# One block later, in two parts, in turn: re-ordered waits in an alignment kernel

## The chip, the cores and the metric

The kernel runs on one core of a Trainium2 chip. Its time is the device time in microseconds (us), the median of three runs. The engines are TensorE (PE; its weight loads are PEld), VectorE (DVE), ScalarE (ACT), GpSimd (POOL) and SyncE (SP), which issues the large transfers. They run their own instruction streams and meet at semaphores.

## The reference

A hidden state `x` (8 batches of 56 tokens, 128 features) passes four gated layers, each on a layer normalization of `x`. The change touches the first only: a dynamic time warping (DTW) of the 1500 context rows of a batch against its 56 normalized tokens.

```python
D = sqrt(max(aa + bb - 2 * a @ b.T, 0))             # distances, 1500 x 56
R[i, j] = D[i, j] + min(R[i-1, j], R[i, j-1], R[i-1, j-1])
# backtrack from the end: at each cell the smallest of diagonal, up, left
expanded[j] = sum of the context rows i that the path meets at token j
x = x + tanh(g_xattn[0]) * expanded
```

The other layers, in order: a product-key memory (8 heads, one of 8192 experts), a cross attention on the context (16 heads) and a mixture of 8 experts with two chosen.

## The kernel before

Every engine's work is written out by hand in one block of code per engine; the order in the code is the order on the engine, and `wait_ge` and `then_inc` are the only links between them.

**Start.** `centre(0)`, `mean_of(0)`, `variance_of(0)` and a root on ScalarE normalize all 448 tokens. The scaled tokens `xm2` are then the weights of the distance products.

**Distance pass.** The context is cut into 12 units (3 pieces of 500 rows by 4 pairs of batches). For unit `u` TensorE makes products and sums of squares (`dots`, L1282 and L1286; the two batches of a pair go to the two halves of the array's columns, h = 0 and 1), VectorE adds the norms (`d2_of`, L912), TensorE transposes the result (`turn`, L1297), and ScalarE takes the root (`dist_of`, L619) and squares a later unit (`squares`, L614). After each four units TensorE lays the distances of five columns out by lane (`lane_columns`, L1320), and ScalarE copies them (`lane_distances`, L633).

**Columns stage.** The 1500 rows of a batch lie as 15 lanes of 100, so the recurrence runs over 70 skewed columns ("steps"), each a minimum, a shuffle of the lanes' last element and a scan on VectorE (L1197, L1198, L1202). Five columns make a block, 14 blocks in all. For the way back each block k needs, in this order: inputs on VectorE (`jump_inputs`: what is left of what, and the rise), signs of the rises on ScalarE (`rise_signs`, L655), flags of rows not left on VectorE (`rows_not_left`, L1180), codes on TensorE in bank `ps[3]` (`jump_codes`, L1350 to L1353) and a scan on VectorE that turns codes into jump targets (`jump_targets`, L1185). Between them TensorE and ScalarE project the attention's keys: 32 pieces, each rounded to bfloat16 three times (`key_step`; ScalarE's first rounding is L642, the two others L648, TensorE's subtraction L1334), stored by SyncE (L413) out of a ring of four slots; the same queue loads four of the context's batches (L420).

**Hops.** 69 hops between VectorE (L1224) and TensorE (L1383) follow the targets backwards.

**Sums.** ScalarE makes path starts (L685), VectorE masks of them (L1249, 15 slabs of 100 rows for each pair of batches), and TensorE sums the rows (`sums`, L1410): for one batch of a pair all 15 slabs into partitions 0 to 55 of a bank, then for the other into 64 to 119.

```python
                for s in range(NS):
                    rows = nat[:, b, s, :] if b < RING else \
...
                    last = nc.tensor.matmul(ps[SUM_BANK[g]][64 * par:64 * par + NJ, 0:D],
                                            Pm[:, g % 2, s, par * NJ:(par + 1) * NJ], rows,
```

Of the kernel before, what the change touches and what calls it, by code (L numbers as in the profile page):

```python
# [17 lines left out]
P = 128  # L18
# [9 lines left out]
def build_gated_layers(nc, x_T, ctx_T, ctx_nat, g_xattn, g_ffn, w_q, keys, w_tab, Wq, bq, Wk, bk, Wv, bv, Wo, bo,  # L28
# [6 lines left out]
    C = 100  # L35
# [55 lines left out]
    LN_BANK = (0, 0, 7, 0, 3, 0, 3)  # L91
    TILES = (range(3), range(3, 4))
    assert CUT % NJ == 0

    with ExitStack() as ctx:
# [100 lines left out]
        pad0 = sb("pad0", [P, 1])  # L196

# [199 lines left out]

        R_slot = lambda k, n, lo, cnt: view(R[:, :], [[SLOT, n], [1, cnt]], k * SLOT + lo)
# [81 lines left out]
        def _(pool):  # L480
# [28 lines left out]
            pool.wait_ge(s_rise, NTB)  # L509
# [92 lines left out]
        def _(act):  # L602
# [21 lines left out]
            act.wait_ge(s_var, 1)  # L624
            act.wait_ge(s_mw, 1)
            nc.scalar.activation(rstd[:, :], ps[0][:, 0:TOK], ACT.Sqrt, bias=epsc[:, 0:1]).then_inc(s_std, 1)
# [24 lines left out]
            def rise_signs(k):  # L651
                act.wait_ge(s_rise, k + 1)
                if k >= 1:
                    act.wait_ge(s_nv, k)
                nc.scalar.activation(rises, rise[k % 2][:, :], ACT.Sign).then_inc(s_sgn, 1)  # L655

            for u in range(UN):
                dist_of(u)
                if u + SQ_RING < UN:
                    squares(u + SQ_RING)  # L660
                if u % PAIRS == 0 and u > 0:
                    lane_distances(u // PAIRS - 1)
                if u == 9:
                    rise_signs(0)
            lane_distances(2)
            act.wait_ge(s_wk, 16 * 4)
# [8 lines left out]
            rise_signs(NTB - 1)  # L675
            for n in range(NKP, NKP + 2):
                key_step(n)

# [32 lines left out]
            def deviation(k):  # L711
                lo, hi = LN_COLS[k]
                act.wait_ge(s_var, k + 1)
# [117 lines left out]
        def _(ve):  # L831
# [17 lines left out]
            nc.vector.memset(dist[:, NB * BS:NB * BS + P], BIG)  # L849
            link(nc.vector.memset(gate[:, :], 0.0))  # L850
# [18 lines left out]
            def centre(k):  # L869
                lo, hi = LN_COLS[k]  # L870
                ve.wait_ge(s_mean, k + 1)
# [3 lines left out]
            def scale(k):  # L875
                lo, hi = LN_COLS[k]
                ve.wait_ge(s_std, k + 1)
# [3 lines left out]
            centre(0)  # L881
# [9 lines left out]

            ve.wait_ge(s_std, 1)
            ve.wait_ge(s_xmz, 1)
            xn_b = xnT[:, :].rearrange("p (b j) -> p b j", j=NJ)
            for b0, b1 in ((0, 2), (2, NB)):
                lo, hi = b0 * NJ, b1 * NJ
                link(nc.vector.reciprocal(rstd[:, lo:hi], rstd[:, lo:hi]))
                link(nc.vector.tensor_tensor(xnT[:, lo:hi], xc[:, lo:hi], rstd[:, lo:hi], ALU.mult))
                nc.vector.tensor_scalar(xm2[:, b0:b1, 0:NJ], xn_b[:, b0:b1, :], -2.0, None, ALU.mult
                                        ).then_inc(s_xm, 1)  # L900
            nc.vector.tensor_tensor(xn2[:, :, 0:NJ], xn_b, xn_b, ALU.mult).then_inc(s_cen, 1)
            ve.wait_ge(s_bb, 1)
            nc.vector.tensor_copy(bbc[:, :], ps[1][:, 0:PAIRS]).then_inc(s_bbe, 1)
# [11 lines left out]
            for u in range(PAIRS + 1):  # L915
# [253 lines left out]
            def jump_inputs(k):  # L1169

                t = k * TB
                nc.vector.tensor_tensor(three(left[k % 2]), R_slot(t, TB, 1, C), R_slot(t, TB, 0, C), ALU.is_lt)
                nc.vector.tensor_tensor(three(rise[k % 2]), R_slot(t + 1, TB, 0, C),
                                        three(mring[:, (k % 2) * N_B:(k % 2 + 1) * N_B]), ALU.subtract
# [3 lines left out]

# [503 lines left out]
```

## Time and profile before

| what | us |
|---|---|
| median of the runs | 619.45 |
| the three runs | 618.71, 620.27, 619.45 |
| the profiled execution | 617.01 |
| its span, first to last instruction | 615.2 |
| TensorE busy | 450.4 (73%) |
| VectorE busy | 373.0 (61%) |
| ScalarE busy | 261.8 (43%) |

A busy share is a mean over stages with different limits. A row of the timeline names an engine's instruction, its line, its shape and, in square brackets, how long the engine stood before it and for whom. Each matmul in full precision shows as two instructions.

### The profile page before, as it was taken

The numbers are of one execution on the slowest core, as the hardware profiler recorded it, in microseconds if no ns is written. First come the engines' busy times: TensorE is split into PE (matmuls) and PEld (weight loads), VectorE is DVE, ScalarE is ACT, GpSimd is POOL, SyncE is SP. The second block draws the span as 40 slices with busy tenths as digits, with TensorE's granted clock in tenths as the row PEclk, the third lists the DMA queues.
The fourth block names the chain that finished last, engine by engine and source line by source line (L and its number), as shares of the span: only waits on it lengthen the run. The fifth ranks groups of instructions, "written<-read, shape, count | busy, mean of one in ns | idle before, by whom it ended". The sixth has DMA issues, their size and how long they took to land.

```text
span 615.2 us, 9679 instructions
## 1 busy us (share of the span) xinstructions
PE 450.4 (73%) x3777; PEld 269.3 (44%) x3777; DVE 373.0 (61%) x987; ACT 261.8 (43%) x447; POOL 86.3 (14%) x104
## 2 busy tenths in 40 slices
PE   3987667664422389656663678999998999959996
PEld 1333333332111289346551324665665656634442
DVE  7345866879666563493067586778778777152222
ACT  4443565656100084113231116655664665725442
POOL 1000000000100000677538000011011101100000
PEclk9988887879555569877585669999999999969998
DMA  8300255532433000042229700337525634000000
GB/s 298 121 2 0 68 158 154 162 111 88 118 108 80 0 2 1 14 84 84 75 72 221 158 0 1 77 78 152 122 63 120 152 93 184 2 2 0 0 1 15
DMA packets 35933, 49.83 MB, mean 81 GB/s; under 512 B 9296, under 2 KB 25744, under 8 KB 35888
## 3 DMA queue, kind: packets, MB, share of 16 engines
q1 hardware_dynamic: 34064, 45.55, 28.3%
q0 software_dynamic: 1536, 3.67, 2.1%
q8 instruction: 30, 0.49, 0.3%
q14 instruction: 15, 0.12, 0.1%
q10 hardware_dynamic: 288, 0.00, 0.0%
HBM read 39.76 MB, written 9.45 MB: 80 GB/s over the span
## 4 chain that ended last, share of the span: by engine, by line
PE 53%; DVE 26%; issue 6%; ACT 6%; DMA 5%; SPq 1%; another core or an unknown queue 1%; POOL 0%; DVEq 0%; ACTq 0%
DVE mx L1023 8%; PE banks L1544 8%; PE banks L1520 7%; DVE work L1224 5%; PE banks L1410 5%; PE banks L1468 4%; PE banks L1614 4%; PE banks L1622 4%; PE banks L1572 3%; DMA key_parts<-arena 3%; PE banks L1383 2%; PE banks L1489 2%; PE banks L1282 2%; PE banks L1286 2%; DVE arena L1202 2%
## 5 line engine op out<-in xcount | busy, mean ns | idle before, releaser
L1023 DVE TENSOR_REDUCE mx<-banks 112x1 f32<-112x500 f32 x192 | 118.8, 673 | 36.1 <-PE banks L1520 36.1
L789 ACT ACTIVATE arena<-banks 128x896 f32<-128x896 f32 x96 | 87.9, 917 | 62.6 <-PE banks L1572 61.2
L1520 PE MATMUL banks<-ctxT,arena 128*112 128x500 bf16 x144 | 58.4, 415 | 10.2 <-DVE mx L1023 8.3
L1544 PE MATMUL banks<-arena 128*32 128x112 f32 (+1 forms) x1536 | 57.0, 265 | 0.9 <-ACT arena L789 0.9
L1572 PE MATMUL banks<-arena,ctxT 128*128 128x112 bf16 (+1 forms) x576 | 47.2, 213 | 0.7 <-issue 0.7
L1468 PE MATMUL banks<-work,ctxT 128*128 128x128 f32 x192 | 34.6, 357 | 16.3 <-issue 10.6
L1572 PEld LDWEIGHTS banks<-arena,ctxT 128*128 128x128 bf16 (+1 forms) x576 | 38.9, 103 | 15.6 <-issue 4.5
L685 ACT ACTIVATE work<-work,rowc 100x112 f32<-100x112 f32 x60 | 17.2, 379 | 58.8 <-DVE work L1240 54.5
L1544 PEld LDWEIGHTS banks<-arena 128*32 128x32 f32 (+1 forms) x1536 | 33.6, 109 | 17.7 <-issue 12.4
L1224 DVE SCALAR_TENSOR_TENSOR work<-twice,banks,arena 128x202 f32<-128x202 f32 x68 | 29.5, 434 | 19.2 <-PE banks L1383 19.2
L1383 PE MATMUL banks<-acc,blk 128*128 128x1 f16 x69 | 12.8, 186 | 38.2 <-DVE work L1224 38.2
L1468 PEld LDWEIGHTS banks<-work,ctxT 128*128 128x128 f32 x192 | 32.2, 260 | 19.5 <-issue 11.6
L1202 DVE TENSOR_TENSOR_SCAN arena<-work,arena 128x100 f32<-128x100 f32 x70 | 29.8, 426 | 17.4 <-ACT work L633 15.1
L552 POOL DMA_INDIRECT arena<-in_w_tab,idx x32 | 33.7, 1052 | 10.5 <-issue 9.4
L1327 PE MATMUL banks<-ctxT,Wk_sb 128*128 128x375 f32 x64 | 32.0, 592 | 0.0
L1520 PEld LDWEIGHTS banks<-ctxT,arena 128*112 128x112 bf16 x144 | 18.5, 129 | 29.9 <-DVE mx L1023 20.9
L1614 PE MATMUL banks<-xnT,arena 128*128 128x448 f32 x64 | 31.6, 583 | 0.0
L804 ACT ACTIVATE arena<-banks,b1s 128x448 f32<-128x448 f32 x32 | 20.1, 632 | 26.5 <-PE banks L1614 26.5
L741 ACT ACTIVATE arena<-banks 128x512 f32<-128x512 f32 (+2 forms) x32 | 14.7, 487 | 35.0 <-PE banks L1468 15.9
L1622 PE MATMUL banks<-arena 128*128 128x448 f32 x64 | 29.2, 541 | 0.0
L1410 PE MATMUL banks<-arena 100*56 100x128 f32 x240 | 27.9, 293 | 1.6 <-DVE arena L1249 1.6
L1410 PEld LDWEIGHTS banks<-arena 100*56 100x56 f32 x240 | 27.1, 142 | 2.0 <-DVE arena L1249 1.8
(252 smaller groups left out, 734.1 us busy)
## 6 DMA issues: line engine op xcount, KB each, us to landing
ctxT<-key_parts SPq DMA_DIRECT2D x36, 375.0 KB, 7.8
key_parts<-arena SPq DMA_DIRECT2D x24, 281.2 KB, 2.9
ctxT<-in_ctx_T SPq DMA_DIRECT2D x12, 500.0 KB, 8.8
arena<-in_ctx_nat SPq DMA_DIRECT2D x8, 750.0 KB
arena<-key_parts SPq DMA_DIRECT2D x12, 375.0 KB, 12.0
key_parts<-work SPq DMA_DIRECT2D x8, 281.2 KB, 3.0
arena<-in_L_ffn_W SPq DMA_DIRECT2D x1, 2048.0 KB, 8.8
arena<-in_L_ffn_w_q SPq DMA_DIRECT2D x1, 512.0 KB, 5.8
```

What stands on the lines that cost most here:

```text
L552: nc.gpsimd.indirect_dma_start(out=gath[:, t, h, :], out_offset=None, in_=w_tab[:, :], in_offset=bass.IndirectOffsetOnAxis(ap=idx[:, c:c + ...
L789: nc.scalar.activation(Pt[0:rows, g % 2, :].rearrange("p (a n) -> p a n", a=2), banks[0:rows, 2 + 2 * (g % 2):4 + 2 * (g % 2), 0:HQ // 2], ...
L1023: nc.vector.tensor_reduce(mx3[:, b % 2, u // NPIECE, u % NPIECE:u % NPIECE + 1], ps[k % (6 if b == 0 else 2)][0:2 * NJ, 0:PIECE], AX_X, AL ...
L1202: nc.vector.tensor_tensor_scan(view(R, [[1, C]], (t + 1) * SLOT + 1), m, d, R[:, (t + 1) * SLOT:(t + 1) * SLOT + 1], ALU.min, ALU.add).the ...
L1224: nc.vector.scalar_tensor_tensor(out=hit_at.rearrange("p (c k) -> p c k", k=2), in0=twice[:, :].rearrange("p (c k) -> p c k", k=2), scalar ...
L1410: last = nc.tensor.matmul(ps[SUM_BANK[g]][64 * par:64 * par + NJ, 0:D], Pm[:, g % 2, s, par * NJ:(par + 1) * NJ], rows, start=(s == 0), st ...
L1468: last = nc.tensor.matmul(ps[4 + n % 2][0:rows, k * D:(k + 1) * D], ctxT[:, b * NI + c * P:b * NI + c * P + rows], Wv_sb, start=True, stop ...
L1520: nc.tensor.matmul(ps[k % ring][0:2 * NJ, 0:PIECE], QP[:, u // NPIECE, b, :], KP[b % 3][:, u // NPIECE, (u % NPIECE) * PIECE:(u % NPIECE + ...
L1544: last = nc.tensor.matmul(ps[6 + b % 2][q:q + 32, o:o + 2 * NJ], vals[0:rows, v0:v0 + 32], Pt[0:rows, g % 2, 2 * t * NJ:2 * (t + 1) * NJ], ...
L1572: last = nc.tensor.matmul(bank[0:rows, o:o + 2 * NJ], KP[b % 3][:, m, c * P:c * P + rows], QP[:, m, b, :], start=True, stop=True)
L1614: nc.tensor.matmul(ps[5 + i % 2][:, 0:TOK], W1s[:, e, c * P:(c + 1) * P], xnT[:, :], start=True, stop=True).then_inc(s_h, 1)
L1622: nc.tensor.matmul(ps[7 if e % 2 else 0][:, 0:TOK], W2s[:, i, :], hT[:, i % 4, :], start=(c == 0), stop=(c == FC - 1)).then_inc(s_yu, 1)
```

## The change

- **First normalization in two parts.** Mean, centring, variance, root and scaling run for the first two batches (112 tokens) and for the other six (336), in two banks. On VectorE the centring moves ahead of the small set-up operations, and the constants for later stages behind the scaling.
- **Distance pass.** Six squared distances stand ahead of the columns instead of five, and the others at other columns (`D2_AT`). `lane_columns` moves behind the next unit's `dots` and `turn`; ScalarE's `lane_distances` moves ahead of that unit's root.
- **Flags one block later.** `rows_not_left` of block k stands behind the first column of block k+2 (it was behind the fourth of block k+1), `rise_signs` behind the first key step of a chunk, `jump_codes` one chunk later, in two banks in turn.
- **Last block in two parts.** Block 13 becomes four columns and one (`CODES`), so that the four columns' inputs come ahead of the last column.
- **Sums of a pair in turn.** The two batches of a pair alternate slab by slab.
- **Tanh of the gates** moves from ScalarE's start to behind its keys, with a root behind it.

```diff
+    PAIR_COLS = ((0, 2 * NJ), (2 * NJ, TOK))
+    CODES = [(k * TB, TB) for k in range(NTB - 1)] + [(STEPS - TB, TB - 1), (STEPS - 1, 1)]
+    NCODES = len(CODES)
...
-            act.wait_ge(s_small, 32)
-            nc.scalar.activation(gt[:, :], g4[:, :], ACT.Tanh).then_inc(s_gate, 1)
...
-            nc.scalar.activation(rstd[:, :], ps[0][:, 0:TOK], ACT.Sqrt, bias=epsc[:, 0:1]).then_inc(s_std, 1)
+            for i, (lo, hi) in enumerate(PAIR_COLS):
+                act.wait_ge(s_var, i + 1)
+                nc.scalar.activation(rstd[:, lo:hi], ps[i][:, lo:hi], ACT.Sqrt, bias=epsc[:, 0:1]).then_inc(s_std, 1)
...
             for u in range(UN):
+                if u % PAIRS == 1 and u > 1:
+                    lane_distances(u // PAIRS - 1)
                 dist_of(u)
                 if u + SQ_RING < UN:
                     squares(u + SQ_RING)
-                if u % PAIRS == 0 and u > 0:
-                    lane_distances(u // PAIRS - 1)
...
             for k in range(2, NTB):
-                rise_signs(k - 1)
                 for i in KEY_STEPS[k]:
                     key_step(i)
+                    if i == KEY_STEPS[k][0]:
+                        rise_signs(k - 1)
...
+            nc.scalar.activation(gt[:, :], g4[:, :], ACT.Tanh).then_inc(s_gate, 1)
+            nc.scalar.activation(warm[:, :], epsc[:, :], ACT.Sqrt)
...
-            for u in range(PAIRS + 1):
+            for u in range(PAIRS + 2):
                 d2_of(u)
...
-            D2_AT = {2: 5, 4: 6, 5: 7, 7: 9, 9: 10, 10: 11}
+            D2_AT = {1: (6,), 3: (7,), 5: (8, 9), 7: (10,), 8: (11,)}
...
+                if t % TB == 0 and t >= 2 * TB:
+                    rows_not_left(t // TB - 2)
                 if t % TB == 1 and t >= TB:
                     jump_inputs(t // TB - 1)
-                if t % TB == 3 and t >= TB:
-                    rows_not_left(t // TB - 1)
+                if t == STEPS - 2:
+                    rows_not_left(NTB - 2)
+                    ve.wait_ge(s_scan, t + 1)
+                    ve.wait_ge(s_code, NTB - 2)
+                    jump_inputs(NTB - 1)
...
                     if i == KEY_STEPS[k][0]:
-                        jump_codes(k - 1)
+                        jump_codes(k - 2)
...
+                for s in slabs:
+                    for par in range(2):
+                        b = 2 * g + par
```

How the order moves is shown at three places. First TensorE in the distance pass, around the first lane copy; L1297 (L1321 in the change) is `turn`, L1320 (L1347) `lane_columns`, L1282 and L1286 (L1306 and L1310) are `dots`. Before:

```order
L1297 MATMUL banks<-ident,arena 100x128 [waits distances_ready,squared_distances_ready]
L1297 MATMUL banks<-ident,arena 100x128 x4
L1320 MATMUL banks<-ident,arena 128x100 [waits distances_ready]
L1320 MATMUL banks<-ident,arena 128x100 x4
L1282 MATMUL banks<-ctxT,arena 64x500 [waits squared_distances_ready,context_piece_loaded5]
```

And in the change:

```order
L1306 MATMUL banks<-ctxT,arena 64x500 [waits squared_distances_ready,context_piece_loaded5]
L1306 MATMUL banks<-ctxT,arena 64x500
L1310 MATMUL banks<-arena,ones 64x500 [waits context_squared]
L1310 MATMUL banks<-arena,ones 64x500
L1321 MATMUL banks<-ident,arena 100x128 [waits distances_ready,squared_distances_ready]
L1321 MATMUL banks<-ident,arena 100x128 x4
L1347 MATMUL banks<-ident,arena 128x100 [waits distances_ready]
```

The lane copy, which waits for the roots of unit 3, now stands behind the products of unit 5 and the turn of unit 4.

Second VectorE at the end of the distance pass's first six units; L912 (L928) is `d2_of`, the three rows after it are one column. Before:

```order
L912 TENSOR_SCALAR arena<-banks,bbc 128x500 x5
L1197 TENSOR_TENSOR work<-arena 128x100
L1198 STREAM_SHUFFLE arena<-arena 128x1
L1202 SCALAR_TENSOR_TENSOR arena<-work,arena 128x100
L1197 TENSOR_TENSOR work<-arena 128x100
L1198 STREAM_SHUFFLE arena<-arena 128x1
L1202 SCALAR_TENSOR_TENSOR arena<-work,arena 128x100
L912 TENSOR_SCALAR arena<-banks,bbc 128x500
```

And in the change:

```order
L928 TENSOR_SCALAR arena<-banks,bbc 128x500 x6
L1214 TENSOR_TENSOR work<-arena 128x100
L1215 STREAM_SHUFFLE arena<-arena 128x1
L1219 SCALAR_TENSOR_TENSOR arena<-work,arena 128x100
L928 TENSOR_SCALAR arena<-banks,bbc 128x500
```

The sixth squared distance stands ahead of the first column, not behind the second, and the seventh behind the first.

Third VectorE at the end of the columns; L1172 and L1173 (L1188 and L1189) are `jump_inputs`, L1180 (L1197) `rows_not_left`, L1185 (L1204) `jump_targets`, L1202 (L1219) the last column's scan. Before:

```order
L1202 SCALAR_TENSOR_TENSOR arena<-work,arena 128x100 [waits dve_done]
L1185 SCALAR_TENSOR_TENSOR arena<-work,banks 128x505 [waits jump_codes_ready]
L1172 TENSOR_TENSOR work<-arena 128x500 [waits column_scanned]
L1173 TENSOR_TENSOR work<-arena,work 128x500
L1185 SCALAR_TENSOR_TENSOR arena<-work,banks 128x505 [waits jump_codes_ready]
L1180 TENSOR_TENSOR work<-work 128x500 [waits signs_of_rises_ready]
L1185 SCALAR_TENSOR_TENSOR arena<-work,banks 128x505 [waits jump_codes_ready]
```

And in the change:

```order
L1219 SCALAR_TENSOR_TENSOR arena<-work,arena 128x100 [waits dve_done]
L1204 SCALAR_TENSOR_TENSOR arena<-work,banks 128x505 [waits jump_codes_ready]
L1197 TENSOR_TENSOR work<-work 128x400 [waits signs_of_rises_ready,column_scanned]
L1188 TENSOR_TENSOR left_last<-arena 128x100
L1189 TENSOR_TENSOR work<-arena,work 128x100
L1204 SCALAR_TENSOR_TENSOR arena<-work,banks 128x505 [waits jump_codes_ready]
L1197 TENSOR_TENSOR work<-work,left_last 128x100 [waits signs_of_rises_ready]
L1204 SCALAR_TENSOR_TENSOR arena<-work,banks 128x404 [waits jump_codes_ready]
L1204 SCALAR_TENSOR_TENSOR arena<-work,banks 128x101 [waits jump_codes_ready]
```

Behind the last column the inputs of 500 elements have become inputs of 100; those of the other 400 stand ahead of it. The last block's flags and targets are two pieces each.

## Rows read from the trace of the kernel before

**Rows 1.** Stretches: busy us by engine (instructions), PEclk, DMA share, GB/s.
```profile
60.60:159.80 99.20, 65.56 (x223) 30.08 (x221) 77.85 (x291) 59.37 (x120) 1.90 (x6) 0.83 0.39 122
...
218.60:221.00 2.40, 2.37 (x11) 2.37 (x12) 1.04 (x4) 2.40 (x9) 0.00 (x0) 0.50 0.00 0
```

**Rows 2.** Timeline of the start: start us, us, engine, line, operation.
```profile
5.26 0.15 DVE L853 TENSOR_SCALAR lane_i<-pidx 128x1 int32<-128x1 int32 x1
...
7.34 1.28 ACT L626 ACT_TABLE_LOAD   x1
7.67 0.62 DVE L872 TENSOR_TENSOR xc<-xT,banks 128x448 f32<-128x448 f32 x1
...
10.90 0.63 ACT L626 ACTIVATE rstd<-banks,epsc 128x448 f32<-128x448 f32 x1 [2.28 <-PE banks L1270]
...
13.13 1.94 PE L1282 MATMUL banks<-ctxT,arena 128*64 128x500 f32 x4 [2.26 <-DVE arena L899]
```

**Rows 3.** Chain of waits in the distance pass: start us, us, what.
```profile
20.22 0.99 PE banks L1282 x4
21.21 0.84 PE banks L1286 x4
22.05 0.68 PE banks L1297 x5
...
57.60 1.26 ACT arena L619 x2
...
59.10 0.82 PE banks L1320 x5
```

**Rows 4.** Timeline late in the distance pass.
```profile
52.73 0.75 PE L1297 MATMUL banks<-ident,arena 128*100 128x128 f32 x5 [3.48 <-DVE arena L912]
...
60.63 0.43 DVE L1202 TENSOR_TENSOR_SCAN arena<-work,arena 128x100 f32<-128x100 f32 x1 [3.28 <-ACT work L633]
```

**Rows 5.** Waits up to 250 us: total us, times, longest.
```profile
DVE work L1180 <- ACT work L655: 16.9, 9, 3.5
...
PE banks L1350 <- DVE arena L1185: 13.0, 10, 1.8
ACT arena L642 <- DMA key_parts<-arena: 12.8, 7, 3.4
```

**Rows 6.** Timeline of the columns stage, ScalarE's and one of VectorE's.
```profile
68.70 0.58 ACT L642 ACTIVATE work<-banks,cols 128x375 bf16<-128x375 f32 x1 [2.43 <-PE banks L1327]
...
125.89 0.58 ACT L642 ACTIVATE arena<-banks,cols 128x375 bf16<-128x375 f32 x1 [1.52 <-DMA key_parts<-arena]
...
131.48 0.59 ACT L633 ACTIVATE work<-banks 128x500 f32<-128x500 f32 x1 [2.70 <-PE banks L1320]
...
132.61 0.42 DVE L1180 TENSOR_TENSOR work<-work 128x500 f16<-128x500 f16 x1 [1.74 <-ACT work L655]
```

**Rows 7.** Timeline of VectorE's jump-target scans, the last columns.
```profile
146.36 1.18 DVE L1185 TENSOR_TENSOR_SCAN arena<-work,banks 128x505 f16<-128x505 f32 x1
...
152.71 1.18 DVE L1185 TENSOR_TENSOR_SCAN arena<-work,banks 128x505 f16<-128x505 f32 x1
...
158.56 1.21 DVE L1185 TENSOR_TENSOR_SCAN arena<-work,banks 128x505 f16<-128x505 f32 x1 [1.54 <-PE banks L1353]
```

**Rows 8.** Timeline of the sums and of the starts of their masks.
```profile
218.63 15.12 PE L1410 MATMUL banks<-arena 100*56 100x128 f32 x120 [1.62 <-DVE arena L1249]
...
219.54 5.96 ACT L685 ACTIVATE work<-work,rowc 100x112 f32<-100x112 f32 x21
...
235.61 9.26 PE L1410 MATMUL banks<-arena 100*56 100x128 f32 x90
...
245.28 3.48 PE L1410 MATMUL banks<-arena 100*56 100x128 f32 x30
```

**Rows 9.** The sums' line: duration ns, min/median/max, first and last start.
```profile
L1410 PE MATMUL banks<-arena x240: 272/273/462, 218.6 to 248.5; 100*56 100x128 f32 x120
```

**Rows 10.** Chain of waits in the attention: the weighing of the values.
```profile
427.53 0.83 PE banks L1544 x16
```

More of the change, by code:

```diff
@@ L1368, in _ @@
             key_step(0)
-            jump_codes(0)
             lane_columns(3)
@@ L1374, in _ @@
                     if i == KEY_STEPS[k][0]:
-                        jump_codes(k - 1)
+                        jump_codes(k - 2)
                 if k + 2 < NTB:
                     lane_columns(k + 2)
-            jump_codes(NTB - 1)
+            for k in range(NTB - 2, NCODES):
+                jump_codes(k)
             key_step(NKP)
@@ L1400, in _, with sums @@
             last.then_inc(s_foldT, 1)
-            def sums(g, par):
-                b = 2 * g + par
-                if par == 0:
+            def sums(g, slabs):
+                if slabs[0] == 0:
                     pe.wait_ge(s_pm, NS * (g + 1))
-                pe.wait_ge(s_nat2[b], 16)
-                for s in range(NS):
-                    rows = nat[:, b, s, :] if b < RING else \
-                        dist[:, ((b - RING) * NS + s) * D:((b - RING) * NS + s + 1) * D]
-                    last = nc.tensor.matmul(ps[SUM_BANK[g]][64 * par:64 * par + NJ, 0:D],
-                                            Pm[:, g % 2, s, par * NJ:(par + 1) * NJ], rows,
-                                            start=(s == 0), stop=(s == NS - 1))
-                if par == 1:
+                    pe.wait_ge(s_nat2[2 * g], 16)
+                    pe.wait_ge(s_nat2[2 * g + 1], 16)
+                for s in slabs:
+                    for par in range(2):
+                        b = 2 * g + par
+                        rows = nat[:, b, s, :] if b < RING else \
+                            dist[:, ((b - RING) * NS + s) * D:((b - RING) * NS + s + 1) * D]
+                        last = nc.tensor.matmul(ps[SUM_BANK[g]][64 * par:64 * par + NJ, 0:D],
+                                                Pm[:, g % 2, s, par * NJ:(par + 1) * NJ], rows,
+                                                start=(s == 0), stop=(s == NS - 1), skip_group_check=True)
+                if slabs[-1] == NS - 1:
                     last.then_inc(s_ex, 1)
@@ L1431, in tokens @@
                 last.then_inc(s_xnk, 1)
-            sums(0, 0)
-            sums(0, 1)
-            sums(1, 0)
-            sums(1, 1)
+            sums(0, range(NS))
+            sums(1, range(NS))
             pe.wait_ge(s_foldc, 1)
@@ L1442, in _ @@
             last.then_inc(s_fold, 1)
-            sums(2, 0)
-            sums(2, 1)
-            sums(3, 0)
+            sums(2, range(NS))
+            sums(3, range(NS // 2))
             sums_transposed(0)
-            sums(3, 1)
+            sums(3, range(NS // 2, NS))
             pe.wait_ge(s_xr, 1)
```

116 lines of the change are left out of this document (67 added, 49 removed).

## The prediction

> **What bounds the kernel now.** I read the clock and busy shares by stage first, then the chain of waits, then the timelines of the places that the change touches. Between 60.6 and 159.8 us, where the alignment's 70 columns run, no engine is full: VectorE is busy 77.9 of 99.2 us [rows 1]. So that stage is bound by waits, and the change touches mostly waits. Four places matter.
>
> At the start VectorE does small set-up work from 5.26 and centres the tokens only at 7.67; ScalarE's root follows at 10.90, and the first distance product stands at 13.13 [rows 2].
>
> In the distance pass (17.6 to 60) TensorE works through twelve units: products 0.99, squares 0.84, turn 0.68 [rows 3]. At 52.73 it has stood 3.48 us for VectorE's squared distances, which queue behind column steps; column 10 gets its distances at 60.63 [rows 4].
>
> In the columns stage VectorE waited nine times, 16.9 us, for the signs of a block; TensorE ten times, 13.0 us, for a jump-target scan, ahead of its key work; and ScalarE 12.8 us in seven waits on one buffer for a key store to land before it could reuse the slot [rows 5]. The first two are what the change moves. The third is a loop of its own (round, store, reuse a ring slot) that it leaves alone.
>
> In the sums (218.63 to 248.76) TensorE is the chain itself: 120, 90 and 30 matmuls back to back [rows 8].
>
> **The change, part by part.** *Start.* The first two batches' centring now stands ahead of the set-up. ScalarE's table load ends at 8.62 (7.34 and 1.28) as before, since the squares ahead of it don't move; the first root is then done near 9.0. VectorE centres 448 columns in two parts as the mean lands, until about 7.75 (two operations of 0.62 in all, [rows 2], behind a mean that ends near 6.8), then does half a microsecond of memset (an estimate) and 2.4 us of set-up (5.26 to 7.67), and inverts at 10.65 where it could at 11.53 (10.90 and 0.63). That is 0.9 us, and the distance product moves from 13.13 to 12.2. Bounds: nothing, if the mean's two parts take longer; 1.5, if the memset is hidden.
>
> *Distance pass.* Unit 2's products, at 20.22 before, start at 19.3. From there to the last turn TensorE has ten products and squares (18.3), eleven turns (7.5) and two lane copies (1.6, at 0.82): 27.4 us. The sixth squared distance is now ahead of the columns and the later ones come one or two columns sooner, so the 3.48 us stall goes. Waits that remain: turn 10 stands some 0.4 us for its squared distance (behind block 0's jump inputs) and turn 11 0.8 (a column step and the squared distance itself). That gives 47.9. Then a root (1.26 for two, 0.63), the third lane copy (0.82, [rows 3]) and ScalarE's copy (0.59, [rows 6]): column 10 at 50.0 instead of 60.63, **10.6 us** sooner with the start's 0.9 in it. Bounds: 7, if a stall of the size seen remains; 11.8, if the two waits don't come.
>
> *Columns stage.* Block k's flags are made 4 columns after its inputs, not 2, and TensorE's codes for a block come a block later and alternate between two banks, so the 13.0 us of waits for a scan should go. Only the first of them lay ahead of the store loop: key 3 at 68.70 stood 2.43 us for TensorE's key product [rows 6]. After that the stores pace ScalarE (12.8 us of waits), so the loop keeps its length and only shifts: by 10.6 and 2.4, 13.0 in all. Key 22, at 125.89, comes at 112.9, and the lane copy of block 11, at 131.48, at 118.5.
>
> VectorE then hangs on the signs of block 8, which now stand behind key 22's three activations (0.58 each, overlapping, some 1.5) and take about as long as one: 115.0. From there the block has four columns, the next inputs and a scan left, 5.5 us of its 6.35 (from one scan at 146.36 to the next at 152.71, [rows 7]); block 11 starts at 120.5. Before, it started at 134.8 (two periods back from 146.36, plus that scan's 1.1). So VectorE is 14.3 us ahead here. Bounds: 10.6, if the stores give nothing back; 18, if it isn't the stores that hold it.
>
> *The end of the columns.* Block 13 now also holds block 11's flags (0.42, [rows 6]) and its own first four columns' inputs (two operations on as many elements in full precision; I estimate 1.0 from the flags' 0.42 in half precision), and block 11 a rest of a wait for signs (0.5, an estimate). Behind the last column stood 5.9 us (153.9 to 159.77), 1.54 of it a wait for TensorE [rows 7]. Now, scaled by the columns from the same rows: flags of four columns 0.35, inputs of one 0.45, a full scan 1.18, flags 0.2, scans of four columns 0.95 and of one 0.3: 3.4, while TensorE's codes lie beside the scans. Net 0.6 sooner; bounds -1.5 and 2. The 69 hops that follow start **14.9 us** sooner. The Tanh and the roots' table loads behind the keys fall under the hops, where ScalarE has nothing to do; without that cover they would cost 2.6 (two of 1.28).
>
> *Sums.* Each matmul of 128 columns takes 0.103 us (9.26 for 90, [rows 8]), all into one half of the array's columns, then all into the other. The change alternates halves. The distance products, which alternate halves already, take 0.84 to 0.99 us for four of 500 columns [rows 3], 0.21 to 0.25 each; at the sums' 0.8 ns per column it would be 0.40. So two halves overlap, by 0.52 to 0.62. The attention's weighing, which goes round four strips, takes 0.83 for 16 of 112 columns [rows 10], 0.052 each where the sums' rate gives 0.090: 0.58. I take **0.060**. The clock: the stage begins at half the full rate [rows 1], the 1.2 GHz level, after a stage of short work; 120 matmuls took 15.12 where 0.103 makes 12.4, so 2.8 us of loss, some 5.6 us at half rate. In those the new kernel does 47 of pair 0's 60 (at twice 0.06), the other 13 take 0.8: 225.0. Pair 1: 228.6. The fold between (1.86, from 233.75 to 235.61): 230.5. Pair 2: 234.1. Are the masks there? ScalarE makes one start in 0.284 (5.96 for 21); from 219.54 the last 45 are done by 232.3, so pair 3's masks wait for nobody. Then 28 matmuls, the transposes (0.41) and 32: 238.1 instead of 248.76, **10.6 us**. Bounds: nothing, if the halves don't overlap; 12.5, when pair 3 starts with its masks at 232.6.
>
> The Trainium skill (TensorE: Matmul & The Clock Gate, section Back-to-back issue gap) speaks against so much: it puts a stream of weight load and matmul pairs with 128 columns at about 81 ns each. By it the sums would end at 242.2 and give 6.6, and the kernel would take 598.0 us; the weighing's 52 ns in [rows 10] stands against it, though at 112 columns and narrower weights.
>
> What follows the sums only shifts: its loads are issued behind the sums' transposes, and no wait there is for anything earlier.
>
> **Sum.** 14.9 and 10.6 are 25.5 us. The profiled execution took 617.01 us (its span 615.2 and 1.8 around it), so 591.5. The median of the runs is 619.45, 2.44 above that execution; on it, **594.0**.
>
> **The rivals.**
> *Weight loads pace the sums.* Each matmul has a load of its own. At 32 columns of weights a pair takes 0.052, at 128 (the fold: 16 in 1.86) 0.116; the 56 of the sums lie at 0.068, with some friction 0.075. Then 225.2, 229.7, 231.6, 236.1, 238.2, 238.6, 241.0: 7.8 gained, 596.8. For it: the weights are nearly twice as wide as the weighing's. The rule of the Trainium skill named above (TensorE: Matmul & The Clock Gate, Back-to-back issue gap) belongs to this rival.
> *The columns stage keeps its whole length*, since the signs now stand behind key activations that wait for stores: 10.6 and 0.6 from the first two stages, 10.6 from the sums: 597.7. Against: the key at 68.70 waited for no store.
> *Halves don't overlap when both accumulate in one bank*, so that this part doesn't do what it says: 619.45 - 14.9 = 604.6. Against: the distance products do it in one bank [rows 3].
> *The stores don't pace the stage*: VectorE runs free from 50.0, twelve periods of 6.35, 1.4 and 3.4 make 131.0, 28.8 sooner; 580.1. Against: the 12.8 us of waits for stores [rows 5].
> *Slower.* If each change of half waits until the matmul before has left the array, a matmul costs its whole 0.273 [rows 9]: 240 make 65.5, the sums end at 286.4, 37.6 later; less 14.9 that is 642.2. It decides from 0.178 us per matmul (27.8 us of matmuls and 14.9 more, over 240). The alternating products at 0.21 for 500 columns speak against it.
>
> **How the numbers follow.** Chances: the forecast 0.55, paced loads 0.12, the full columns stage 0.12, no overlap 0.08, free columns 0.05, slower by the array's emptying 0.03, other things 0.05, of which 0.02 at no change and 0.01 at a loss. Taken together, faster by over 0.3% (which is about what a measurement of this kernel can tell from no change) 0.94, within 0.3% 0.02, slower 0.04. The likeliest case alone spans 588 to 600 by its bounds. The range of 8 in 10 takes in paced loads, the full columns stage and no overlap: 587 to 606; free columns and the loss stay out.
>
> **What would show it.** In the new profile: the first distance product near 12.2; the scan of column 10 near 50, with no wait of TensorE for squared distances over 1 us; the jump codes without waits for a scan; ScalarE still waiting some 12 us for stores; the first hop near 144.9; 60 sums of a pair in some 3.6 us once the clock is at its upper level, and the whole stage 19.5 us long instead of 30.1. The prediction is wrong if stores land otherwise once the signs have moved, or if the spacing in the sums isn't near 0.06.

## The result, and the profile after

The changed kernel takes 594.85 us (median of 10 runs, 591.38 to 596.82) where the kernel before, run beside it, takes 620.28. The ratio is 0.9579, 95% interval 0.9548 to 0.961; the forecast was 594.0. The profiled execution has this span and mean granted clock:

```profile
core 0: 590.1 us, clock 0.832
```

That is 25.1 us less than the 615.2 of before. Where they came from is read at four marks, in the order of the program.

*Start and distance pass.* TensorE's first distance product, and VectorE's scan of column 10 (start, duration, and in brackets the idle time ahead of it with what ended it):

```profile
12.22 1.93 PE L1306 MATMUL banks<-ctxT,arena 128*64 128x500 f32 x4 [3.01 <-DVE arena L906]
```
```profile
50.20 0.43 DVE L1219 TENSOR_TENSOR_SCAN arena<-work,arena 128x100 f32<-128x100 f32 x1 [1.35 <-ACT work L643]
```

The product stood at 13.13 [rows 2] and column 10 at 60.63 [rows 4]. So this stage gave 10.4 us.

*Columns.* Waits of VectorE, then of TensorE, then of ScalarE between 45 and 150 us (total, times, longest):

```profile
DVE arena L1204 <- PE banks L1382: 15.3, 5, 4.2
```
```profile
PE banks L1361 <- ACT arena L652: 15.6, 13, 2.9
...
PE banks L1378 <- DVE work L1197: 3.1, 3, 1.6
```
```profile
ACT arena L652 <- DMA key_parts<-arena: 13.6, 8, 3.2
...
ACT work L652 <- DMA key_parts<-work: 2.6, 3, 1.5
```

Two waits of [rows 5] are gone: VectorE's for signs (16.9 us) and TensorE's for a jump-target scan (13.0). In their place VectorE's jump-target scans (L1204) wait 15.3 us for codes (L1382), and ScalarE's first roundings (L652) still wait 16.2 us, in 11, for a key store to land. The last waiting scan and the next one, and then the end of the columns from the last column's scan to the first hop (L1248):

```profile
115.52 1.21 DVE L1204 TENSOR_TENSOR_SCAN arena<-work,banks 128x505 f16<-128x505 f32 x1 [4.15 <-PE banks L1382]
121.90 1.19 DVE L1204 TENSOR_TENSOR_SCAN arena<-work,banks 128x505 f16<-128x505 f32 x1
...
141.78 0.42 DVE L1219 TENSOR_TENSOR_SCAN arena<-work,arena 128x100 f32<-128x100 f32 x1
142.12 1.18 DVE L1204 TENSOR_TENSOR_SCAN arena<-work,banks 128x505 f16<-128x505 f32 x1
...
143.82 1.20 DVE L1204 TENSOR_TENSOR_SCAN arena<-work,banks 128x505 f16<-128x505 f32 x1
...
145.04 1.25 DVE L1204 TENSOR_TENSOR_SCAN arena<-work,banks 128x404 f16<-128x404 f32 x2
...
146.32 0.43 DVE L1248 SCALAR_TENSOR_TENSOR work<-twice,e_last,arena 128x202 f32<-128x202 f32 x1
```

The first hop starts at 146.32, before at 159.80: 13.5 us sooner. From the last column's scan to it pass 4.5 us and no wait; before they were 7.4 (152.37 to 159.80), with 1.54 for TensorE [rows 7].

*Sums.* TensorE's timeline from the first matmul of the sums (L1441) to the mean behind them (L1288):

```profile
205.14 9.67 PE L1441 MATMUL banks<-arena 100*56 100x128 f32 x120 [1.62 <-DVE arena L1273]
...
216.67 5.02 PE L1441 MATMUL banks<-arena 100*56 100x128 f32 x88
...
222.10 1.96 PE L1441 MATMUL banks<-arena 100*56 100x128 f32 x32
223.99 0.83 PE L1288 MATMUL banks<-xT,meanw 128*128 128x336 f32 x2
```

120 matmuls take 9.67 instead of 15.12 us, and 88 take 5.02, 0.057 each, where 90 took 9.26, 0.103 each [rows 8]. The stage is 18.9 us long (205.14 to 224.06) instead of 30.1: 11.2 sooner. 13.5 and 11.2 are 24.7, and the mean behind the sums stands 24.7 us sooner (223.99 against 248.69).

So the marks read, in us sooner, 10.4 (distance pass), 3.1 (columns) and 11.2 (sums); the forecast had 10.6, 4.3 and 10.6.

### The profile page after: what moved, and what is told of

It is laid out like the page before. It is cut to its first block, busy times and chain, and to the rows that moved or that the text cites. A ratio compares the mean times of both kernels' runs of the same rounds, so it can differ in the third digit from the quotient of the medians.

```text
span 590.1 us, 9706 instructions
## 1 busy us (share of the span) xinstructions
PE 438.5 (74%) x3784; PEld 258.3 (44%) x3784; DVE 373.2 (63%) x993; ACT 265.2 (45%) x452; POOL 86.8 (15%) x104
## 4 chain that ended last, share of the span: by engine, by line
PE 53%; DVE 28%; ACT 6%; DMA 5%; issue 5%; another core or an unknown queue 2%; DVEq 0%; ACTq 0%
DVE mx L1039 9%; PE banks L1572 8%; PE banks L1548 7%; DVE work L1248 5%; PE banks L1496 5%; PE banks L1642 4%; PE banks L1650 4%; DMA key_parts<-arena 4%; PE banks L1600 3%; PE banks L1441 3%; PE banks L1412 2%; PE banks L1517 2%; PE banks L1306 2%; PE banks L1310 2%
## 5 line engine op out<-in xcount | busy, mean ns | idle before, releaser
L1496 PE MATMUL banks<-work,ctxT 128*128 128x128 f32 x192 | 34.1, 354 | 17.8 <-ACT arena L755 10.9
L1248 DVE SCALAR_TENSOR_TENSOR work<-twice,banks,arena 128x202 f32<-128x202 f32 x68 | 29.5, 434 | 19.2 <-PE banks L1412 19.2
L1219 DVE TENSOR_TENSOR_SCAN arena<-work,arena 128x100 f32<-128x100 f32 x70 | 29.9, 427 | 7.4 <-ACT work L643 5.0
L1361 PE MATMUL banks<-arena,minusb 128*128 128x375 bf16 x48 | 17.8, 392 | 16.9 <-ACT arena L652 15.6
L1170 DVE SCALAR_TENSOR_TENSOR xc<-banks,b2s,arena 128x448 f32<-128x448 f32 x7 | 4.8, 684 | 35.3 <-PE banks L1650 35.3
```

Of the source, the lines that this page charges most:

```text
L1219: nc.vector.tensor_tensor_scan(view(R, [[1, C]], (t + 1) * SLOT + 1), m, d, R[:, (t + 1) * SLOT:(t + 1) * SLOT + 1], ALU.min, ALU.add).the ...
L1248: nc.vector.scalar_tensor_tensor(out=hit_at.rearrange("p (c k) -> p c k", k=2), in0=twice[:, :].rearrange("p (c k) -> p c k", k=2), scalar ...
L1496: last = nc.tensor.matmul(ps[4 + n % 2][0:rows, k * D:(k + 1) * D], ctxT[:, b * NI + c * P:b * NI + c * P + rows], Wv_sb, start=True, stop ...
```

## Experiments

Each run is compared with the kernel before by its ratio, and stands beside the changed kernel's 0.9579. A ratio carries some 0.004 (about 2.5 us) to either side at five rounds, and up to 0.008 (5 us) at three; so marks in the traces decide what is smaller.

**One part undone or done alone.** The sums of the changed kernel batch by batch again:

```diff
-            sums(0, range(NS))
-            sums(1, range(NS))
+            sums(0, 0)
+            sums(0, 1)
+            sums(1, 0)
+            sums(1, 1)
...
```

> The changed kernel, with the sums alone put back: all 30 slabs of one batch, then all 30 of the other. If taking the two batches of a pair in turn is what shortened the stage of the sums (30.1 us before, 18.9 us after), the first 120 products take 15 us again, the later ones 0.103 us each, the stage 30 us, and the time is 594.9 + 11.2 = 606.1 us. If instead the stage was shortened by what stands ahead of it (masks and halves that come earlier), it keeps 19 us and the time 595 us.

Measured: 604.66 us, ratio 0.9719 (0.9656 to 0.9783), so 8.7 us above the changed kernel (0.0140 of 620.3), from end to end of the two intervals 2.9 to 14.6. TensorE's timeline of the sums:

```profile
204.42 13.80 PE L1439 MATMUL banks<-arena 100*56 100x128 f32 x120 [1.62 <-DVE arena L1273]
...
220.07 9.26 PE L1439 MATMUL banks<-arena 100*56 100x128 f32 x90
...
229.74 3.48 PE L1439 MATMUL banks<-arena 100*56 100x128 f32 x30
```

The 9.26 for 90 and 3.48 for 30 are those of [rows 8] to the hundredth. The stage is 28.8 us long, 9.9 more than in the changed kernel; it isn't 11.2 because the granted clock rose earlier here (0.86 between 207 and 210 us, where the changed kernel had 0.50).

The same part alone in the kernel before:

```diff
-                for s in range(NS):
...
+                for s in slabs:
+                    for par in range(2):
...
```

> The kernel before, with the sums alone taken in turn. If the four parts of the change add up, this one gives 11.2 us by itself: 620.3 - 11.2 = 609.1 us, and its first 120 products take about 9.7 us. If the sums gain only because the parts ahead of them brought masks or halves earlier, it gives less than 3 us: 617 to 620 us.

Measured: 608.92 us, ratio 0.9784 (0.971 to 0.9859), expected 609.1. The stage of the sums takes 19.2 us (220.82 to 240.04), with 5.02 for 88 matmuls, 10.9 us less than before; the ratio gives 13.4 us, 8.7 to 18.0 by its interval. The part is worth some 11 us by itself, also without the parts ahead of it.

Whether it is the other half of the array's columns that helps, or only another accumulator (`g` chooses the bank, `par` the half):

```diff
-            sums(0, range(NS))
-            sums(1, range(NS))
+            for par in range(2):
+                for s in range(NS):
+                    for g in range(2):
...
```

> The changed kernel, with the first two pairs of batches regrouped: products alternate between two banks, but in the same 64 columns of the array (first batch of pair 0 and first batch of pair 1 in turn, then their second batches). If it is the two halves of the columns that work at the same time, the 120 products of these pairs take 0.103 to 0.126 us each again, 12.4 to 15.1 us, against 9.7 in the changed kernel. If a change of the accumulator is enough, they take 9.7 us as in the changed kernel. The masks of pairs 2 and 3 wait for both first pairs here, so the total is not comparable: 600 to 612 us.

```profile
213.07 15.68 PE L1474 MATMUL banks<-arena 100*56 100x128 f32 x120 [7.55 <-DVE arena L1273]
```

15.68 us for 120, in the one execution of this run: alternating between banks gives nothing. At a granted clock of 1.00, the 2.4 GHz level, 31 of these matmuls pass in 3 us, in the changed kernel 53 (the last three of them the transposes behind its 88):

```profile
219.00:222.00 3.00, 3.00 (x31) 3.00 (x30) 0.00 (x0) 0.00 (x0) 0.00 (x0) 1.00 0.00 0
```
```profile
207.00:210.00 3.00, 3.00 (x32) 3.00 (x30) 3.00 (x12) 3.00 (x12) 0.00 (x0) 0.50 0.00 0
219.00:222.00 3.00, 3.00 (x53) 2.75 (x49) 0.15 (x1) 1.81 (x6) 0.00 (x0) 1.00 0.02 5
```

(stretch, length, then busy us and instructions of TensorE, its weight loads, VectorE, ScalarE and GpSimd, granted clock, DMA; first this run, then the changed kernel.) Alternating halves at a granted clock of 0.50 is as fast (32 in 3 us) as one half at 1.00 (31). The total of 608.52 us holds waits of its own, as expected.

The order of the distance pass undone, lane copies on ScalarE and TensorE included:

```diff
-            for u in range(PAIRS + 2):
+            for u in range(PAIRS + 1):
...
-            D2_AT = {1: (6,), 3: (7,), 5: (8, 9), 7: (10,), 8: (11,)}
+            D2_AT = {2: (5,), 4: (6,), 5: (7, 8), 7: (9,), 9: (10,), 10: (11,)}
...
```

> The changed kernel, with the order of the distance pass alone put back (distances 5 to 11 behind the columns where they stood, lane copies behind the roots). My theory: column 10 starts at 60.1 us again instead of 50.2, the columns behind it move with it by the whole 10 us, and the time is 594.9 + 9.9 = 604.8 us. Rival: the columns behind hang on the key stores, which were waited for 16 us there and can take up such a delay; then the first jump comes less than 3 us later and the time is 595 to 598 us.

Measured: 600.65 us, ratio 0.9671 (0.9593 to 0.9749), 5.7 us above the changed kernel (-1.1 to 12.5 from end to end of the intervals), between the 604.8 of the theory and the rival's 598. The trace says which of them holds. Column 10 and the first hop:

```profile
60.47 0.42 DVE L1219 TENSOR_TENSOR_SCAN arena<-work,arena 128x100 f32<-128x100 f32 x1 [3.02 <-ACT work L643]
```
```profile
156.59 0.43 DVE L1248 SCALAR_TENSOR_TENSOR work<-twice,e_last,arena 128x202 f32<-128x202 f32 x1
```

Both are 10.3 us later than in the changed kernel: the columns stage keeps its length and only shifts, so the stores don't take the delay up. The span is 8.8 us longer. The earlier start is still in this run (first product at 12.42 instead of 13.13), and yet column 10 is only 0.16 us sooner than the 60.63 of [rows 4]; nearly all of the 10.4 us belongs to the order.

The last block in one part, behind the last column:

```diff
-    CODES = [(k * TB, TB) for k in range(NTB - 1)] + [(STEPS - TB, TB - 1), (STEPS - 1, 1)]
+    CODES = [(k * TB, TB) for k in range(NTB)]
...
```

> The changed kernel, with the last block's flags and codes in one part, behind the last column. From the last column scan to the first jump took 5.9 us before and takes 2.9 us after. My theory: the two parts and the second bank are the reason, and with one part it takes 4.5 to 6 us: the time is 596.5 to 598 us. Rival: the shorter end comes of flags and codes that are one block later everywhere, and the split gives nothing: 595 us.

Measured: 599.03 us, ratio 0.9608 (0.9572 to 0.9645). VectorE behind the last column:

```profile
144.35 0.43 DVE L1218 TENSOR_TENSOR_SCAN arena<-work,arena 128x100 f32<-128x100 f32 x1
...
147.73 1.21 DVE L1203 TENSOR_TENSOR_SCAN arena<-work,banks 128x505 f16<-128x505 f32 x1 [0.36 <-PE banks L1376]
...
150.79 1.21 DVE L1203 TENSOR_TENSOR_SCAN arena<-work,banks 128x505 f16<-128x505 f32 x1 [1.54 <-PE banks L1376]
...
152.03 0.43 DVE L1242 SCALAR_TENSOR_TENSOR work<-twice,e_last,arena 128x202 f32<-128x202 f32 x1
```

From the last column to the first hop it takes 7.7 us, as before the change (7.4), with the same wait of 1.54; split, it takes 4.5. The split costs 1.2 us in the block itself (column 55 to 69 takes 18.4 us with it, 17.3 without), so it is worth 2.0 net. The ratio, 1.8 us above the changed kernel's, is too close to say it alone. By the trace my theory held; the rival, that the later flags shorten the end, fell.

The first normalization in one part:

```diff
-            for i, (lo, hi) in enumerate(PAIR_COLS):
-                act.wait_ge(s_var, i + 1)
-                nc.scalar.activation(rstd[:, lo:hi], ps[i][:, lo:hi], ACT.Sqrt, bias=epsc[:, 0:1]).then_inc(s_std, 1)
+            act.wait_ge(s_var, 1)
+            nc.scalar.activation(rstd[:, :], ps[0][:, 0:TOK], ACT.Sqrt, bias=epsc[:, 0:1]).then_inc(s_std, 1)
...
```

(VectorE's centring and TensorE's mean and variance go back to one part with it.)

> The changed kernel, with the first normalization in one part. My theory: the first product starts at 13.1 us instead of 12.2, but only 0.5 us of it reaches the second product, so column 10 and the first jump come 0.5 us later and the time is 595.4 us, which the times can hardly tell from 594.9; the trace shows it. Rival: all of the 0.9 us reaches the end (595.8 us), or nothing does, since the clock of TensorE rises later when the first product starts earlier (594.9 us).

Measured: 600.1 us, ratio 0.9603 (0.9567 to 0.9639), and the first product at 14.47, not 13.1:

```profile
10.94 1.28 ACT L635 ACT_TABLE_LOAD   x1 [3.70 <-PE banks L1290]
12.24 0.64 ACT L635 ACTIVATE rstd<-banks,epsc 128x448 f32<-128x448 f32 x1
```

My edit left the two waits ahead of the root in the changed kernel's order, and the root's table load now stands behind the wait for the variance instead of at 7.34 [rows 2]. The product is 1.3 us later than even in the kernel before, which is this run's own, so it doesn't price the part.

**The columns stage.** Flags, signs and codes of a block put back to where they stood:

```diff
-                if t % TB == 0 and t >= 2 * TB:
-                    rows_not_left(t // TB - 2)
+                if t % TB == 3 and t >= TB:
+                    rows_not_left(t // TB - 1)
...
-                        jump_codes(k - 2)
+                        jump_codes(k - 1)
...
```

> The changed kernel, with flags, signs and codes of a block put back where they stood (signs ahead of the key steps of a round, flags three columns after the inputs, codes of the block just left); the two banks and the last block in two parts stay. My theory: TensorE and ScalarE wait for column scans again (13.0 us of TensorE's waits before), the first jump comes 2 to 4 us later than 146.3 us, and the time is 597 to 599 us. Rival: the waits of 15.3 us for codes, which the changed kernel has instead, cost as much as those did; then the time is 594 to 596 us.

Measured: 599.03 us beside a kernel before of 624.50, ratio 0.9592 (0.9559 to 0.9626): the changed kernel's, within the intervals. The first hop is 3.2 us later (149.53), but column 10 had been 5.4 later already (55.55), as TensorE's first products went on at half their later pace for longer (last section). VectorE's waits between 45 and 130 us:

```profile
DVE work L1196 <- ACT work L665: 16.3, 8, 3.0
```

The waits for signs are back, 16.3 us where the changed kernel has 15.3 for codes. From column 10 to column 55 this run takes 71.2 us. The runs with the later flags and four slots, the changed kernel and its repeat among them, took 72.3 to 76.2 in seven profiles with the codes behind the first key step on TensorE and all stores on one queue; the kernel before took 74.5. Moving the flags gained nothing that can be seen; the rival held.

Codes ahead of the first key step of their round, so that they don't stand behind a key:

```diff
+                jump_codes(k - 2)
                 for i in KEY_STEPS[k]:
                     key_step(i)
-                    if i == KEY_STEPS[k][0]:
-                        jump_codes(k - 2)
```

> The changed kernel, with the codes of a block ahead of the first key step of their round on TensorE instead of behind it. My theory: jump targets waited 15.3 us in 5 only because their codes stood behind a key step that waits for a store; those waits fall under 4 us, the columns then hang on lane copies alone, block 11 starts at about 119 instead of 123 us, and the time is 594.9 - 4 = 590.9 us. Rival: the key loop itself sets the end; the codes then wait for flags, hold up the key steps by as much, and the time stays 594 to 596 us.

Measured: 595.49 us, ratio 0.9541 (0.9509 to 0.9572). That is 2.4 us under the changed kernel with overlapping intervals, so the time tells neither the rival's nothing nor the theory's 4 us. VectorE's waits do:

```profile
DVE arena L1204 <- PE banks L1382: 11.3, 5, 4.8
DVE work L1197 <- ACT work L665: 3.7, 3, 2.0
```

11.3 and 3.7 are 15.0 us again, not under 4, and columns 10 to 55 take 73.2. My theory fell: whichever way these stand, VectorE waits some 15 us. It is held by something behind them all. ScalarE's waits for stores are 15.4 us too. The next two theories were about those.

Half the key stores on a second queue:

```diff
             for n in range(NKP):
-                store_keys(n)
+                if n % 2 == 0:
+                    store_keys(n)
...
+                        if x == 2 and m % 2 == 1:
+                            act.wait_ge(s_kx[2], m + 1)
...
+                            act.dma_start(key_parts[m // KPB, :, :, i:i + KPIECE].rearrange("x p i -> p x i"),
+                                          kq[m % KRING]).then_inc(s_kd[m % KRING], 16)
```

> The changed kernel, with the key stores of odd number issued by ScalarE on its own DMA queue, those of even number by SyncE as before. My theory now: in all runs so far VectorE waits about 15 us in the columns, for codes or for signs, whichever way these stand, because the key loop sets the pace, and that loop is paced by its stores (ScalarE waited 16.2 us in 11 for them; some 115 GB/s flow on one queue while they run). With two queues ScalarE's waits for stores fall under 6 us, VectorE's waits for codes fall with them, column 55 starts 5 to 10 us earlier after column 10 than the 73.2 us of the changed kernel, and the time is 585 to 590 us. Rival: the stores are late because the keys are late (TensorE at half its clock in the loop, its steps in turn with ScalarE's); then the time stays 594 to 596 us.

Measured: 594.47 us, ratio 0.9564 (0.9522 to 0.9606).

```profile
ACT arena L653 <- DMA key_parts<-arena: 10.1, 6, 3.0
...
ACT work L653 <- DMA key_parts<-work: 5.0, 3, 3.2
```

ScalarE still waits 15.1 us for stores and VectorE 16.0 for codes; the second queue isn't what was missing, and that theory fell. The Trainium skill (DMA: Bandwidth & Descriptors, Issuing engines are not separate DMA queues) says why one should not expect more: whichever engine issues a transfer, it ends up on the same 16 DMA engines, and a second issuer saves only issue time. The trace agrees, with 15.1 us of waits against 16.2.

Beside it the changed kernel ran again:

> The changed kernel itself, a second time, beside the run with two queues. Runs with one and the same start so far began their first column at 31.8 to 35.3 us, as the clock of TensorE rose ahead of the second product or later, and their columns 10 to 55 took 71 to 76 us. Expected: the same ratio as the first time, 0.958 within 0.004, and a span within 4 us of 590.

Ratio 0.9605 (0.9568 to 0.9642), as expected; the span of 594.3 us is 4.2 above the first one, just past the 4 expected.

Six slots for the rounded keys instead of four:

```diff
-    KRING = 4
+    KRING = 6
+    KB = 4
...
+        kq_words += [arena[:, o_jump - (r + 1) * KQW:o_jump - r * KQW] for r in range(KRING - KB)]
...
-                if n % 5 == 2 and n // 5 < RING:
+                if n % 5 == 2 and n // 5 < RING - 1:
...
+            for r in range(KB, KRING):
+                sp.wait_ge(s_kd[r], 16 * len(range(r, NKP, KRING)))
+            sp.dma_start(nat[:, RING - 1, :, :], ctx_nat[:, RING - 1, :, :]).then_inc(s_nat2[RING - 1], 16)
...
```

> The changed kernel, with six slots for the rounded keys instead of four (the two new ones lie where the fourth block of rows is loaded later, so that its load moves behind the key stores); the four banks stay. My theory now: the loop's pace is the round trip of one store. A store is issued after a key's third rounding, lands 3.0 us later, and the first rounding of the key four places on waits for its slot, one key step of 1.74 us in between; a second queue changes nothing in that. With two more steps in between ScalarE no longer waits for stores (16.2 us in 11 so far), VectorE's waits for codes (15.3 us in 5) fall under 6 us, column 55 starts 60 to 67 us after column 10 instead of 73.2, and the time is 582 to 589 us. Rival: the loop is paced by TensorE and ScalarE taking turns; ScalarE's waits then move to TensorE's products and the time stays 594 to 598 us.

Measured: **581.74 us, ratio 0.9327 (0.928 to 0.9374)**, 2.6% under the changed kernel's ratio. All waits of VectorE, and ScalarE's for stores, between 45 and 130 us; then how long the stores took to land (min, median, max), here and in the changed kernel; then columns 10 and 55 of this run:

```profile
DVE arena L1224 <- ACT work L648: 3.2, 2, 1.8
```
```profile
ACT work L657 <- DMA key_parts<-work: 0.5, 1, 0.5
```
```profile
DMA to landing us min/median/max: 2.5/3.4/6.8
```
```profile
DMA to landing us min/median/max: 2.6/3.0/6.6
```
```profile
53.65 0.43 DVE L1224 TENSOR_TENSOR_SCAN arena<-work,arena 128x100 f32<-128x100 f32 x1 [1.36 <-ACT work L648]
...
110.95 0.43 DVE L1224 TENSOR_TENSOR_SCAN arena<-work,arena 128x100 f32<-128x100 f32 x1
```

A store isn't faster here, and hardly anyone waits for it: ScalarE's 16.2 us are 0.5, and with them went all of VectorE's 15.3 for codes. Column 55 starts 57.3 us after column 10, and VectorE is busy in 55.1 of them, where the changed kernel took 73.2. The key loop's pace was the round trip of one store through four slots, as the expectation put it (with one number too high: key steps without a wait stand 1.4 us apart in the timeline, not 1.74). One of the four loads of 750 KB that ran beside the stores is also moved here. In the changed kernel it was issued at 104.74, so at most the two waits behind it, 2.39 at 108.60 and 0.98 at 112.63, can be its doing.

TensorE's granted clock is higher as well. Busy times by stretch, of the changed kernel and of this one:

```profile
55.00:65.00 10.00, 6.59 (x26) 2.81 (x24) 9.69 (x37) 6.76 (x15) 0.00 (x0) 0.97 0.50 142
65.00:75.00 10.00, 8.51 (x24) 4.24 (x24) 6.20 (x26) 6.10 (x13) 0.00 (x0) 0.52 0.43 138
...
105.00:115.00 10.00, 6.73 (x20) 2.75 (x19) 6.13 (x24) 5.67 (x13) 0.00 (x0) 0.69 0.56 165
```
```profile
55.00:65.00 10.00, 8.50 (x37) 3.99 (x36) 9.58 (x39) 8.99 (x19) 0.00 (x0) 1.00 0.31 96
65.00:75.00 10.00, 7.89 (x32) 3.62 (x32) 9.68 (x37) 8.01 (x17) 0.00 (x0) 1.00 0.74 213
...
105.00:115.00 10.00, 6.01 (x23) 2.58 (x23) 9.61 (x40) 5.80 (x12) 0.00 (x0) 1.00 0.26 87
```

The changed kernel, where TensorE too stands behind the stores, was granted 0.52 in the stretch from 65 us; with six slots each of the stretches from 55 to 115 us has 1.00. The clock isn't what shortens the stage, though: between columns 10 and 55 two runs with four slots had 0.81 (the changed kernel) and 0.88 (the distance pass undone) and took 73.15 us each, and two with six slots, this and the next, had 1.00 and 0.92 and took 57.3 each.

Both edits together, `KRING = 6` and the codes ahead:

```diff
+                jump_codes(k - 2)
                 for i in KEY_STEPS[k]:
...
```

> Six slots as in the other run, and the codes of a block ahead of the first key step of its round on TensorE. If with free slots the codes' place behind a key step still costs VectorE waits, this one is 1 to 4 us faster than six slots alone. Rival: the codes' wait for flags, now ahead of a key step, holds ScalarE up, and it is the same within 1.5 us or slower.

Measured: 580.25 us, ratio 0.931 (0.9265 to 0.9355); columns 10 to 55 take 57.3 us here too. The ratio is 1.1 us under the other run's, which fits both theory and rival; by the columns the place of the codes gives nothing there, as the rival said. Both versions with six slots beat both kernels.

## Why the time was right, and which steps were not

*The first product* came at 12.22, as worked out. But unit 2's products, put at 19.3, started at 19.62 (20.15 in the timeline of before), so only 0.5 of the 0.9 us reached them. What it is worth at the end is not settled: column 0 of one and the same start began between 31.6 and 35.4 us (below), and the run with the normalization in one part doesn't price it.

*The distance pass* was worked out as 10.6 with column 10 at 50.0; it stands at 50.20, and TensorE's two remaining waits for squared distances were 0.42 and 0.58 us (0.4 and 0.8 in the sum). Undoing its order cost 10.3 us again.

*The columns stage* failed in a step. That the stores keep the loop's length was right: key 22 came at 112.63 (worked out 112.9), the lane copy of block 11 at 118.23 (118.5). But the step "VectorE then hangs on the signs of block 8" named the wrong wait. Signs were waited for no more; the codes of block 7 were, at column 49, just ahead of the place of those signs. On TensorE the codes of a block now stand behind the first key step of their round, whose subtraction (L1361) waits for ScalarE's rounding, which waits for a store:

```profile
112.63 0.58 ACT L652 ACTIVATE arena<-banks,cols 128x375 bf16<-128x375 f32 x1 [0.98 <-DMA key_parts<-arena]
...
113.26 0.96 PE L1361 MATMUL banks<-arena,minusb 128*128 128x375 bf16 x2 [0.94 <-ACT arena L652]
...
114.01 0.63 PE L1378 MATMUL banks<-steps,one 128*128 128x505 f16 x1
```

VectorE got the codes at 115.52, and block 11 started at 123.0 instead of 120.5: 11.8 us sooner, not 14.3. I had counted codes without waits for a scan as pure gain and not asked what then stands ahead of them in the queue. So the key loop shifted by 13.3 (13.0 worked out; key 3 from 68.70 to 55.32, key 22 from 125.89 to 112.63), but VectorE's columns only by 11.8. From column 10 to column 55 the stage is 1.3 us shorter (74.5 to 73.2), which is less than the scatter of the seven profiles above. The forecast had 3.7 there and the rival "the columns stage keeps its whole length" nothing, so on this stretch the rival was the nearer one; that the later flags brought even the 1.3 isn't shown. Whether they pay once there are six slots wasn't tried.

*The end of the columns* gave more than the 0.6: from the scan of column 55, block 11's first, to the first hop it takes 1.7 us less (24.7 to 23.0). The work behind the scan of block 11's targets, worked out as 3.4 us, takes 2.9 (143.3 to 146.2), and for the flags and inputs inside block 13 and a rest of a wait I had charged 1.9, where columns 55 to 69 take 1.2 longer than before (17.3 to 18.4).

*The sums* gave 11.2 for 10.6. The spacing is 0.057 us, 0.060 in the sum, and the lower clock lasted 6.0 us instead of 5.6 (the granted clock between 210 and 213 us is 0.81, so it rose at 211.1). The Trainium skill (TensorE: Matmul & The Clock Gate, Back-to-back issue gap) would have had 81 ns; the trace does not agree for two halves in turn (57 ns), and lies above it (103 ns) for one half alone. Both prices from the rows were near: 0.55 of one half's spacing was measured, against 0.52 to 0.62 from the distance products [rows 3] and 0.58 from the attention's weighing [rows 10].

The misses (2.5 us too much in the columns, 1.1 and 0.6 too little behind) nearly cancel, which is why 594.0 fell on 594.85; that it is so near is luck. The rival "the stores don't pace the stage" was rightly refused for this change: something near its 580.1 us came once the slots were there, 580.25 and 581.74.

## What to carry to other kernels

When an engine waits here in one variant and there in another for the same total, the waits are only where a loop shows; look for the loop's own round trip, here a store that takes 3 us against the number of slots that it may be behind, and count slots before moving instructions. When a wait is taken off an instruction, ask what stands ahead of it in its queue now. Matmuls whose results fill only half of the array's columns are worth issuing in turn between the halves, as here (0.057 us against 0.103).

## What the runs showed of the hardware

- Matmuls (each with its weight load) follow each other at 0.057 us when they take the two halves of the array's columns in turn, and at 0.103 in one half; a change of bank within a half gives nothing (31 in 3 us). Whether it is the matmuls or their weight loads that overlap wasn't separated.
- A second queue for half the stores left the waits for them where they were (15.1 us against 16.2).
- After the same start TensorE's products came to their full pace at different times. The second and third product of the repeat of the changed kernel, and of the run with six slots:

```profile
16.77 1.06 PE L1306 MATMUL banks<-ctxT,arena 128*64 128x500 f32 x4
...
19.28 1.06 PE L1306 MATMUL banks<-ctxT,arena 128*64 128x500 f32 x4
```
```profile
17.72 1.93 PE L1311 MATMUL banks<-ctxT,arena 128*64 128x500 f32 x4
...
22.49 1.66 PE L1311 MATMUL banks<-ctxT,arena 128*64 128x500 f32 x4
```

The one takes 1.06 us from the second product on, the other 1.93 and then 1.66, and starts its third 3.2 us later, though both began their first product within 0.12 us. That is a factor of nearly two, as between TensorE's two clock levels; but the granted clock is recorded as 1.00 in these stretches of both runs, so that the clock did it isn't shown. Column 0 followed at 31.58 and 35.38. So 3.8 us of a single profile's span say nothing of a change.
